# Routing and expert stage of a mixture-of-experts layer in one block, with slots ordered by when their tile is surely full

## The chip, the cores and the metric

One core of a Trainium2 chip. The metric is device time in microseconds (us) of one execution of the whole kernel. PE is TensorE, DVE VectorE, ACT ScalarE, POOL GpSimd and SP the engine that issues most transfers.

## The reference

Four residual blocks on x (32 graphs of 256 nodes, 128 features): a gated graph network, a state-space block, a graph convolution, and a mixture of experts. The change is in the last two:

```python
x = x + _L1_gnn_ref(_layernorm(x, axis=-1), adj, L1_gnn_weight, L1_gnn_bias)
x = x + _L1_ffn_ref(_layernorm(x, axis=-1), L1_ffn_router_w, L1_ffn_w1, L1_ffn_w2, L1_ffn_w3)
...
logits = flat @ router_w.T
probs = jax.nn.softmax(logits, axis=-1)
topk_probs, topk_idx = jax.lax.top_k(probs, TOP_K)
...
h = jax.nn.silu(h1) * h3
y = jnp.einsum('neh,ech->nec', h, w2)
out = jnp.einsum('ne,nec->nc', gates, y)
```

There are 8 experts with 341 hidden units, and each of the 8192 tokens goes to its best two; their gates are renormalised.

## The kernel before

The tokens lie in 64 tiles of 128, in 16 steps of four tiles. Every engine has its own written program inside a block; engines meet only through semaphores, and at the end of a block all of them meet at a barrier. Every stage is unrolled.

The routing block (`dispatch_phase`) runs rounds. In round i, step i is normalised and scaled, step i-1 multiplied with its adjacency (`p_agg`, L1640), step i-2 with the weight (`p_out`, L1648) and added on DVE, step i-3 normalised again, and later rounds transpose it (L1654) and make its logits (L1666). Two steps are a group of eight tiles, so there are eight groups. In round 2n+7 DVE picks the two experts of each token of group n (L1581 to L1596) with ACT's two Exps between; in round 2n+8 PE ranks the tokens in two matmuls (L1660, L1661), and DVE computes gates and addresses (L1602 to L1612). Then POOL scatters the group's eight tiles, one indirect transfer each (L1462), into a buffer in DRAM that has a region for each expert. On DVE nearly every small operation waits for the one before (`then`). After the last group DVE makes the table of slots (`Slots.piece`, L1291 to L1305), in the order of the experts, and the low halves of the weights w1 and w3 (L1626): a weight is split into a high and a low part, and one product is three matmuls (L87 to L89). ACT makes the high parts (L1501). The block ends when the 64 scatters have landed.

The expert block (`expert_phase`) works through slots; a slot is one tile of 128 tokens of one expert. There are two passes, for the first and the second choice, with 71 slots each. Per tick i, slot i is multiplied with w1 and w3 (L87 to L89, into `p_h1` and `p_h3`), ACT takes the Silu (L1766), DVE multiplies (L1800); slot i+2 is transposed (L1841), copied (L1774) and split (L1804); slot i-2's product is transposed (L1845, L1770); slot i-4 gets its second product (L1855) and DVE adds it with its gate to the tile (L1810). POOL sends the tile on (L1752 to the buffer of the second pass, L1750 to the output). SP loads slots (L1741) into 12 buffers `xg`, as far ahead as buffers are free. PE reads a slot's expert from the table `words`. In the first pass, DVE makes the table of the second pass in four pieces, one every four ticks.

Of the kernel before, what the change touches and what calls it, by code (L numbers as in the profile page):

```python
# [21 lines left out]
P = 128  # L22
# [1247 lines left out]

class Slots:
# [4 lines left out]
    def __init__(self, nc, ctx):  # L1276
        def sb(name, shape):
            return ctx.enter_context(nc.sbuf_tensor("slots_" + name, shape, F32))
        self.slot_no, self.tiles, self.ends = sb("no", [P, PASS]), sb("tiles", [P, TOPK, EX]), sb("ends", [P, TOPK, EX])
        self.past, self.part = sb("past", [P, PASS, EX]), sb("part", [P, PASS, EX])  # L1280
        self.exp_f, self.first = sb("exp_f", [P, PASS]), sb("first", [P, PASS])
# [35 lines left out]
def dispatch_phase(nc, w, X, norm, dinv, rows, source, words, filled, pad_at, nothing, slots, experts, adjT_dram, sorted_dram, eye):  # L1317
# [13 lines left out]
    END = STEPS + DEST + 1  # L1331
    w1, w3, w2 = experts
    with ExitStack() as ctx:
# [28 lines left out]
        count = sb("count", [P, TOPK, EX])  # L1362
        tiles_i = sb("tiles_i", [P, TOPK, EX], I32)
# [4 lines left out]
        p_log = ph.psum("p_log", [P, T, EX])  # L1368
        p_rank = ph.psum("p_rank", [P, KE, TG + 1])
        names = ("w_in bias_in picks_in early cleared bases_in carried logs1_done rough1_done norm1_ready xs_by_dve stats2_done mv2_done logs_done rough_done "  # L1370
                 "scale_ready shift_ready xs_ready agg_done aggT_ready out_done biased updated "
                 "xn2_ready xT2_done xT2_ready log_done log_ready chain gaps_ready ex_ready ranked dest_ready gates_ready "
                 "w_hi w_split scattered nothing_ready counted padded tokens_in")
        q = {s: sem(s) for s in names.split()}
        adjT_in = [sem(f"adjT_in{p}") for p in range(ADJ)]
        w_loaded = [sem(f"w_loaded{k}") for k in range(3)]
        block = ctx.enter_context(nc.Block(no_gpsimd_drain=True))
        weights = [(w["w1T"], w1), (w["w3T"], w3)]
        raw = [wk.lo[:, :, 0:H].bitcast(F32) for _, wk in weights]
        W_STEP = (STEPS, STEPS + 2)  # L1380
# [13 lines left out]
        def pad_run(eng, experts_):  # L1394

            for e in experts_:
                at = eng.value_load(pad_at[0:1, e:e + 1], min_val=0, max_val=EX * REGION - P)
                eng.dma_start(sorted_dram[0][bass.ds(at, P)], nothing[:]).then_inc(q["padded"], 16)

        @block.sync  # L1400
        def _(sp):
# [24 lines left out]
            sp.wait_ge(q["counted"], 1)  # L1426
            pad_run(sp, range(0, EX, 2))
            sp.wait_ge(w_loaded[2], 16 * len(CH))
            sp.wait_ge(q["padded"], 16 * (TOPK + EX))

        @block.gpsimd
        def _(pool):
# [6 lines left out]
            pool.tensor_copy(rows[:, :, HOME[1]].bitcast(I32), token_i[:]).then_inc(q["tokens_in"], 1)  # L1439
            pool.wait_ge(q["nothing_ready"], 1)  # L1440
# [3 lines left out]
            for i in range(END + 1):  # L1444
# [10 lines left out]
                n, half = group(i - DEST)  # L1455
                if n is not None and half == GROUP - 1:
                    pool.wait_ge(q["dest_ready"], 2 * (n + 1))
                    pool.wait_ge(q["gates_ready"], 2 * (n + 1))
                    pool.wait_ge(q["xn2_ready"], TG * (n + 1))
                    pool.wait_ge(q["tokens_in"], 2)  # L1460
                    for t in range(n * TG, (n + 1) * TG):
                        pool.indirect_dma_start(sorted_dram[0], bass.IndirectOffsetOnAxis(ap=dest[:, 0, t:t + 1], axis=0), rows[:, t], None,  # L1462
                                                bounds_check=ROWS - 1, oob_is_err=False).then_inc(q["scattered"], 16)
            pool.wait_ge(q["scattered"], 16 * NT)

        @block.scalar
        def _(act):
# [5 lines left out]
            for i in range(END):  # L1473
# [12 lines left out]
                if live(f):  # L1486
# [3 lines left out]
                    act.activation(logits[:, n % 2, half * T:(half + 1) * T], p_log[:], ACT.Copy).then_inc(q["log_ready"], 1)  # L1490
# [20 lines left out]
                n, half = group(i - PICK)  # L1511
                if n is not None and half == GROUP - 1:
                    need(act, q["gates_ready"], 2 * n)
                    act.wait_ge(q["gaps_ready"], 2 * n + 1)
                    act.activation(ex[:], gap[:], ACT.Exp).then_inc(q["ex_ready"], 1)
                    act.wait_ge(q["gaps_ready"], 2 * n + 2)
                    act.activation(e2[:], m2[:], ACT.Exp).then_inc(q["ex_ready"], 1)
            act.wait_ge(q["counted"], 1)
            pad_run(act, range(1, EX, 2))

        @block.vector
        def _(dve):
# [10 lines left out]
            revw = rev[:].rearrange("p (a e) -> p a e", a=1).broadcast_to(full)  # L1533
            dve.wait_ge(q["rough1_done"], 1)
# [7 lines left out]
            for i in range(END):  # L1542
# [29 lines left out]
                n, half = group(i - PICK)  # L1572
# [49 lines left out]
            for piece in range(Slots.PIECES):  # L1622
                slots.piece(dve, 0, piece, source, words, then)
# [322 lines left out]
```

## Time and profile before

| what | value |
|---|---|
| median of 3 runs | 1097.49 us (1097.17 to 1101.68) |
| profiled execution | 1096.82 us, span 1095.1 us |
| busy: PE, DVE, ACT, POOL | 970.5, 769.1, 671.3, 503.7 us |
| routing block | from 644 to 776 us of the span |
| expert block | from 779 us on, first product at 783.87 |

Times in the rows are microseconds from the start of the span unless ns is said. A row of the timeline is start, duration, engine, line, operation, output from inputs, count, and in brackets the idle time before it with what ended it. An engine's busy time doesn't tell what bounds a stage: the stages have different limits.

### The profile page before, as it was taken

How to read it: one execution, taken by the hardware profiler on the slowest of the kernel's cores; microseconds unless marked ns; L12 is line 12 of the kernel's file. 1: busy time of each engine (PE TensorE's matmuls, PEld its weight loads, DVE VectorE, ACT ScalarE, POOL GpSimd, SP SyncE). 2: the span in 40 equal slices, each digit the busy share in tenths (PEclk: the TensorE clock that was granted, in tenths of full speed). 3: DMA queues.
4: the chain of work that ended last, by engine and by line, in shares of the span. 5: the costliest groups of instructions: out<-in, count | busy, mean ns of one | idle time of the engine just before them, and what ended most of it. 6: DMA issues, size and time to landing. Idle time of an engine off the chain costs nothing. (4 is left out here: it accounts for less than half of the span.)

```text
span 1095.1 us, 23331 instructions
## 1 busy us (share of the span) xinstructions
PE 970.5 (89%) x6792; PEld 855.9 (78%) x6792; DVE 769.1 (70%) x2044; ACT 671.3 (61%) x1451; POOL 503.7 (46%) x512
## 2 busy tenths in 40 slices
PE   4999999999999578999999959873399999799997
PEld 3988988998898335766766848762399999799997
DVE  5777877787776668999999758988265555355553
ACT  4566556546655469888898628871255555355553
POOL 5232223222321027877778544667244444244454
PEclk9999999999999799999999989975699999899999
DMA  5311221131110022233333039724345443333331
GB/s 182 98 49 49 67 77 48 48 96 48 48 38 1 25 82 78 78 78 78 78 78 65 14 98 313 224 96 139 93 134 146 123 125 108 87 95 97 96 96 49
DMA packets 82408, 99.15 MB, mean 91 GB/s; under 512 B 9243, under 2 KB 68258, under 8 KB 82186
## 3 DMA queue, kind: packets, MB, share of 16 engines
q1 hardware_dynamic: 72122, 74.24, 24.9%
q0 software_dynamic: 8752, 21.25, 5.6%
q10 hardware_dynamic: 1440, 2.50, 0.7%
q8 instruction: 48, 0.79, 0.3%
q14 instruction: 46, 0.38, 0.1%
HBM read 72.33 MB, written 27.02 MB: 91 GB/s over the span
## 5 line engine op out<-in xcount | busy, mean ns | idle before, releaser
L1855 PE MATMUL e_p_y<-w,e_gT 128*128 (+1 forms) x852 | 118.2, 275 | 0.0
L1800 DVE TENSOR_TENSOR e_g<-e_sl,e_p_h 128x342 f32<-128x342 f32 x142 | 72.6, 511 | 61.9 <-ACT e_sl L1766 53.2
L1752 POOL DMA_INDIRECT sorted_scratch<-e_xg x71 | 69.0, 972 | 91.2 <-DVE e_xg L1810 86.9
L1770 ACT ACTIVATE e_gT<-e_p_gx 128x384 f32<-128x384 f32 x142 | 69.6, 490 | 64.4 <-PE e_p_gx L1845 64.4
L1750 POOL DMA_INDIRECT out<-e_xg x71 | 68.9, 970 | 87.3 <-DVE e_xg L1810 79.9
L1766 ACT ACTIVATE e_sl<-e_p_h 128x342 f32<-128x342 f32 x142 | 64.9, 457 | 70.0 <-PE e_p_h L89 70.0
L1855 PEld LDWEIGHTS e_p_y<-w,e_gT 128*128 128x128 f32 (+1 forms) x852 | 106.1, 191 | 0.4 <-issue 0.4
L87 PE MATMUL e_p_h<-w_hi,e_xT_hi 128*128 x284 | 104.9, 369 | 1.5 <-DVE e_g L1800 0.8
L1804 DVE TENSOR_TENSOR e_xT_lo<-e_p_gx,e_xT_hi 128x128 fp32r<-128x128 f32 x142 | 41.4, 292 | 84.6 <-ACT e_xT_hi L1774 84.0
L1011 DVE SCALAR_TENSOR_TENSOR m_c<-m_p_x,m_vecs,m_c 128x506 f32<-128x506 f32 (+2 forms) x144 | 95.5, 735 | 3.8 <-ACT m_c L875 3.8
L88 PE MATMUL e_p_h<-w_lo,e_xT_hi 128*128 x284 | 92.6, 326 | 0.0
L89 PE MATMUL e_p_h<-w_hi,e_xT_lo 128*128 x284 | 92.4, 326 | 0.0
L1462 POOL DMA_INDIRECT sorted_scratch<-rows,c_dest x64 | 65.9, 1029 | 32.6 <-issue 17.7
L1841 PE MATMUL e_p_gx<-eye,e_xg 128*128 128x128 f32 x142 | 39.8, 281 | 34.3 <-DMA e_xg<-sorted_scratch 34.3
L1845 PE MATMUL e_p_gx<-eye,e_g 128*128 128x128 f32 (+1 forms) x426 | 69.6, 272 | 0.0
L1175 PE MATMUL m_p_zY<-m_xs,m_skip 128*64 128x256 f32 x240 | 65.7, 386 | 1.8 <-ACT m_zs L921 1.8
L1176 PE MATMUL m_p_zY<-m_W,m_xdt 128*64 128x256 f32 x240 | 64.9, 379 | 0.0
L1042 DVE TENSOR_TENSOR m_W<-m_dec,m_p_hG 128x1536 f32<-128x1536 f32 x32 | 54.6, 1747 | 6.2 <-ACT m_dec L940 3.6
L838 POOL TENSOR_TENSOR m_cum<-m_cum,m_never 128x1024 f32<-128x1024 f32 x16 | 37.9, 2369 | 43.5 <-DMA m_cum<-cum_scratch 43.5
L87 PEld LDWEIGHTS e_p_h<-w_hi,e_xT_hi 128*128 128x128 f32 x284 | 55.3, 195 | 2.7 <-issue 2.5
L88 PEld LDWEIGHTS e_p_h<-w_lo,e_xT_hi 128*128 128x128 f32 x284 | 55.4, 195 | 0.0
L380 ACT ACTIVATE g_nm_hi<-g_p_nmp 128x512 fp32r<-128x512 f32 x16 | 9.6, 598 | 74.6 <-PE g_p_nmp L89 74.6
(387 smaller groups left out, 3277.6 us busy)
## 6 DMA issues: line engine op xcount, KB each, us to landing
e_xg<-sorted_scratch SPq DMA_DIRECT2D x142, 130.0 KB, 2.1
m_cum<-cum_scratch SPq DMA_DIRECT2D x16, 1024.0 KB, 7.8
g_adjT<-in_adjT SPq DMA_DIRECT2D x16, 512.0 KB, 3.9
g_adj<-in_adj SPq DMA_DIRECT2D x16, 512.0 KB, 5.0
c_adjT<-in_adjT SPq DMA_DIRECT2D x16, 512.0 KB, 6.7
x_tokens<-in_x SPq DMA_DIRECT2D x16, 256.0 KB, 5.0
sorted_scratch<-nothing SPq DMA_DIRECT2D x2, 1040.0 KB, 9.6
sorted_scratch<-nothing SPq DMA_DIRECT2D x12, 130.0 KB, 3.0
```

The source lines that it names most:

```text
L87: pe.matmul(out, lhsT.hi, rhs.hi, start=start, stop=False)
L88: pe.matmul(out, lhsT.hi, rhs.lo, start=False, stop=False)
L89: return pe.matmul(out, lhsT.lo, rhs.hi, start=False, stop=stop)
L1011: dve.scalar_tensor_tensor(out=out, in0=x, scalar=vecs[:, k * TAPS + tap:k * TAPS + tap + 1], in1=out, op0=ALU.mult, op1=ALU.add).then_inc ...
L1175: pe.matmul(p_to[p0:p0 + HD, k, l0:l0 + N], skip[:, k, p0:p0 + HD], xs[:, v % 3, k, l0:l0 + N], start=True, stop=False)
L1462: pool.indirect_dma_start(sorted_dram[0], bass.IndirectOffsetOnAxis(ap=dest[:, 0, t:t + 1], axis=0), rows[:, t], None, bounds_check=ROWS - ...
L1750: sent = pool.indirect_dma_start(out_dram, home, xg[:, b, RES:RES + P], None, bounds_check=NT * P - 1, oob_is_err=False)
L1752: sent = pool.indirect_dma_start(sorted_dram[1], home, xg[:, b], None, bounds_check=ROWS - 1, oob_is_err=False)
L1770: act.activation(gT[:, c % D3], p_gx[i % 2][:, 0:len(CH)], ACT.Copy).then_inc(q["gT_ready"], 1)
L1800: dve.tensor_tensor(g[:, i % D3], sl[:, i % 2], p_h3[i % 2][:, 0:HP], ALU.mult).then_inc(q["g_ready"], 1)
L1845: last = pe.transpose(p_gx[i % 2][0:r, k, :], g[:, c % D3, h0:h0 + r], eye[:])
L1855: last = pe.matmul(p_y[d % 2][:, 0:P], gT[0:r, d % D3, k], w2k[:, bass.ts(e, P)], start=k == 0, stop=k == len(CH) - 1)
```

## The change

The two blocks become one, `routed_phase`. What is new in it:

- The slots of the first pass are ordered by segments, a segment being the tiles of one expert that become full with one group; the last segment holds the tiles that are only partly filled. SP loads slot u as soon as the groups are sent after which the u-th tile of this order is certain to be full.
- DVE makes the table twice: for the first 32 slots after five groups, and for all slots after the eighth. Either time it computes each segment's end, finds the segment of each slot with one slot on each partition, and two small matmuls on PE (`lines`) turn the columns into a row.
- The rounds run to 18 as before; the picks, gates and addresses of groups 6 and 7 stand between the first ticks of the expert stage on DVE, their Exps on ACT, with the loads of tables that this takes, and their rankings on PE. The low halves of the weights come ahead of the ticks, and w3's high part one round earlier.
- POOL sends group 7's tiles between the first slots' tiles.
- There are 16 gather buffers instead of 12, in the memory of the tokens X; the PSUM banks of the routing serve the ticks. The second products of the first eight slots use one bank, those behind two. The fillers of partly filled regions (`pad`) are written by SP between its loads, and one bank is cleared at the start of the block.

```diff
+GROUPS_ = NT // (2 * T)
+EARLY_GROUPS, EARLY = 5, 32
...
+    LAST_GROUP = GROUPS_ - 1
+    FULL_LOOP = 2 * (LAST_GROUP - 2) + GROUP + DEST
...
+    XG, D3 = 16, 3
+    TURN, TURN_G, DOWN = 2, 2, 4
...
+    FULL_SLOTS = NT - EX + 1
+    ONE_BANK = 8
+    PADS_FROM, PADS2_FROM = XG + 4, XG + 16
...
+        floats = X[:].rearrange("p t d -> p (t d)")
...
+        p_h1, p_h3 = p_agg, p_out
...
+            sp.dma_start(seg_look[:, 1], spread(w["segment_expert"])).then_inc(q["experts_in"], 16)
...
+            groups_seen = 0
+            for t in filter(on, range(TICKS)):
+                k, u, b, n = slot(t)
+                if u == 0 and not k:
+                    sp.wait_ge(q["table_ready"], 1)
+                    sp.wait_ge(q["xs_ready"], scaled(STEPS - 1, False))
+                    sp.wait_ge(q["xs_by_dve"], scaled(STEPS - 1, True))
+                    sp.wait_ge(q["biased"], STEPS)
+                if not k:
+                    while groups_seen < min(GROUPS_, -(-u // TG) + 1):
+                        sp.wait_ge(group_sent[groups_seen], 16 * TG)
+                        groups_seen += 1
+                    if u == EARLY:
+                        sp.wait_ge(q["table_ready"], 2)
+                    if u == FULL_SLOTS:
+                        sp.wait_ge(q["padded"], 16 * (TOPK + EX))
+                    if u == PADS_FROM:
+                        sp.wait_ge(q["counted"], 1)
+                    if PADS_FROM <= u < PADS_FROM + EX:
+                        pad(0, u - PADS_FROM)
...
+                need(sp, scattered[b], 16 * n)
...
+            for t in filter(on, range(TICKS)):
+                k, u, b, _n = slot(t)
+                pool.wait_ge(q["y_ready"], upto_tick(t))
...
+                if not k and u % 2 == 0 and u // 2 < TG:
+                    if u == 0:
+                        group_known(LAST_GROUP)
+                    send_tile(LAST_GROUP * TG + u // 2)
...
+            for i in range(FULL_LOOP):
+                routing(i)
+                if picked(i) is not None:
+                    exponentials(picked(i))
+            routing(FULL_LOOP)
+            for i in range(-TURN, TICKS + TURN_G):
+                if i == -1:
+                    routing(FULL_LOOP + 1)
+                if i == 0:
+                    exponentials(LAST_GROUP - 1)
+                    act.preload_act_table(ACT.Silu)
+                if i == 1:
+                    routing(FULL_LOOP + 2)
+                tick(i)
+                if i == 3:
+                    act.preload_act_table(ACT.Exp)
+                    exponentials(LAST_GROUP)
+                    act.preload_act_table(ACT.Silu)
...
+                if n < LAST_GROUP:
+                    then(dve.tensor_copy(reached[:, n], p_rank[:, 0:EX, TG]))
...
+            def whole_tiles(lines, segs):
+                if lines == EARLY_GROUPS:
+                    dve.wait_ge(q["agg_done"], STEPS)
+                    dve.wait_ge(q["bases_in"], 16)
+                    dve.wait_ge(q["experts_in"], 16)
+                    dve.wait_ge(q["slot_p_ready"], 1)
+                    then(dve.tensor_scalar(tile_no[:, 0], bases[:, 0:EX], 1.0 / P, None, ALU.mult))
+                    then(dve.memset(seg_n[:, SEGS:SEGS + 1], float(NT)))
+                then(dve.tensor_scalar(tiles_i[:, 0:lines], reached[:, 0:lines], 7, None, ALU.arith_shift_right))
+                then(dve.tensor_copy(tile_no[:, 1:1 + lines], tiles_i[:, 0:lines]))
+                flat = tile_no[:].rearrange("p g e -> p (g e)")
+                then(dve.tensor_tensor(seg_n[:, 0:segs], flat[:, EX:EX + segs], flat[:, 0:segs], ALU.subtract))
+            def segment_ends(n):
+                then(dve.tensor_tensor_scan(out=seg_end[:, 0:n], data0=ones[:, 0:n], data1=seg_n[:, 0:n], initial=0.0, op0=ALU.mult, op1=ALU.add))
+                then(dve.tensor_tensor(seg_start[:, 0:n], seg_end[:, 0:n], seg_n[:, 0:n], ALU.subtract))
+                flat = tile_no[:].rearrange("p g e -> p (g e)")
+                m = min(n, SEGS)
+                then(dve.tensor_tensor(seg_look[:, 0, 0:m], flat[:, 0:m], seg_start[:, 0:m], ALU.subtract))
+                if n > SEGS:
+                    then(dve.tensor_scalar(seg_look[:, 0, SEGS:n], seg_start[:, SEGS:n], -1.0, float(EX * PASS), ALU.mult, ALU.add))
+            def slot_columns(n):
+                then(dve.tensor_scalar(seg_in[:, 0:n], seg_start[:, 0:n], slot_p[:, 0:1], None, ALU.is_le))
+                then(dve.scalar_tensor_tensor(out=seg_in[:, 0:n], in0=seg_end[:, 0:n], scalar=slot_p[:, 0:1], in1=seg_in[:, 0:n], op0=ALU.is_gt, op1=ALU.mult))
+                inside = seg_in[:, 0:n].rearrange("p (a s) -> p a s", a=1).broadcast_to([P, 2, n])
+                then(dve.tensor_tensor(seg_pick[:, :, 0:n], seg_look[:, :, 0:n], inside, ALU.mult))
+                then(dve.tensor_reduce(of_slot[:], seg_pick[:, :, 0:n], AX.X, ALU.add))
+                dve.tensor_tensor(of_slot[:, 0:1], of_slot[:, 0:1], slot_p[:, 0:1], ALU.add).then_inc(q["cols_ready"], 1)
+            def slot_lines(k, n, source_line, words_line):
+                dve.wait_ge(q["lines_done"], k + 1)
+                then(dve.tensor_scalar(source_line, p_lines[k][:, 0], float(P), None, ALU.mult))
+                exp_f = slots.exp_f[0:1, 0:n]
+                then(dve.tensor_copy(exp_f, p_lines[k][:, 1]))
+                quad = exp_f.rearrange("p (u j) -> p u j", j=QUAD)
+                for j in reversed(range(QUAD - 1)):
+                    then(dve.scalar_tensor_tensor(out=quad[:, :, j], in0=quad[:, :, j + 1], scalar=float(EX), in1=quad[:, :, j], op0=ALU.mult, op1=ALU.add))
+                dve.tensor_copy(words_line, quad[:, :, 0]).then_inc(q["table_ready"], 1)
...
+            for i in range(FULL_LOOP - 1):
+                routing(i)
+                if picked(i) is not None:
+                    first_choice(picked(i))
+                    second_choice(picked(i))
+                if due(i) is not None:
+                    gates(due(i))
+                    addresses(due(i))
+            whole_tiles(EARLY_GROUPS, EARLY_GROUPS * EX)
+            segment_ends(EARLY_GROUPS * EX)
+            slot_columns(EARLY_GROUPS * EX)
+            routing(FULL_LOOP - 1)
+            slot_lines(0, EARLY, early_source[:], early_words[:])
+            gates(due(FULL_LOOP - 1))
+            addresses(due(FULL_LOOP - 1))
+            low_parts()
+            tick(-2)
+            tick(-1)
+            first_choice(LAST_GROUP - 1)
+            tick(0)
+            second_choice(LAST_GROUP - 1)
+            tick(1)
+            gates(LAST_GROUP - 1)
+            addresses(LAST_GROUP - 1)
+            tick(2)
+            first_choice(LAST_GROUP)
+            tick(3)
+            second_choice(LAST_GROUP)
+            tick(4)
+            gates(LAST_GROUP)
+            tick(5)
+            addresses(LAST_GROUP)
+            final_counts()
+            tick(6)
+            whole_tiles(GROUPS_ + 2, SEGS)
+            tick(7)
+            segment_ends(SEGS + 1)
+            tick(8)
+            slot_columns(SEGS + 1)
+            tick(9)
+            tick(10)
+            slot_lines(1, PASS, source[0:1, 0], words[0:1, 0])
+            tick(11)
+            second_ends()
+            for i in range(12, TICKS + DOWN):
+                tick(i)
...
+                    need(pe, q["y_ready"], o if o < ONE_BANK or o - 1 < ONE_BANK and o % 2 == 0 else o - 1)
...
+            for i in range(FULL_LOOP):
+                if i == FULL_LOOP - 1:
+                    pe.wait_ge(q["p_g_clear"], 1)
+                    lines(0, EARLY)
+                routing(i)
+            routing(FULL_LOOP)
+            for i in range(-TURN, TICKS + DOWN):
+                if i == -1:
+                    routing(FULL_LOOP + 1)
+                if i == 0:
+                    pe.wait_ge(q["aggT_ready"], STEPS)
+                    pe.wait_ge(q["updated"], NT)
+                    pe.wait_ge(q["w_split"], 2)
+                    pe.wait_ge(q["w_hi"], 6)
+                    pe.wait_ge(q["table_ready"], 1)
+                if i == 2:
+                    ranks(LAST_GROUP - 1)
+                if i == DOWN:
+                    pe.wait_ge(w_loaded[2], 16 * len(CH))
+                if i == 5:
+                    ranks(LAST_GROUP)
```

## Rows read from the trace of the kernel before

**Rows 1.** Busy time by stretch: stretch, length, PE, PEld, DVE, ACT, POOL, clock, DMA.
```profile
700.00:730.00 30.00, 24.00 (x154) 21.32 (x153) 26.93 (x147) 24.61 (x69) 21.80 (x23) 0.94 0.53 175
...
746.00:782.00 36.00, 3.57 (x17) 3.24 (x15) 19.82 (x56) 1.95 (x4) 23.78 (x22) 0.50 0.34 116
...
790.00:930.00 140.00, 139.62 (x1088) 138.24 (x1087) 75.98 (x214) 76.16 (x205) 64.17 (x66) 1.00 0.43 127
```

**Rows 2.** Chain that ended last, two neighbouring pieces: start, length, what.
```profile
860.83 0.67 PE e_p_y L1855 x6
862.88 0.67 PE e_p_y L1855 x6
```

**Rows 3.** Waits from 746 to 784: who waited for whom, total, times, longest.
```profile
PE e_p_gx L1841 <- DMA e_xg<-sorted_scratch: 28.7, 2, 28.1
```

**Rows 4.** Timeline, end of the routing block and first product.
```profile
761.71 5.97 DVE L1626 TENSOR_TENSOR w_lo<-w_lo,w_hi 128x2728 fp32r<-128x2728 f32 x2
...
763.01 2.60 POOL L1462 DMA_INDIRECT sorted_scratch<-rows,c_dest  x1 [0.30 <-issue]
...
775.22 0.97 POOL L1462 DMA_INDIRECT sorted_scratch<-rows,c_dest  x1 [0.30 <-issue]
...
783.87 0.65 PE L87 MATMUL e_p_h<-w_hi,e_xT_hi 128*128 x1 [0.35 <-issue]
```

**Rows 5.** Timeline, rounds 17 and 18: group 5's picks, gates and addresses.
```profile
734.20 0.19 DVE L1581 TENSOR_REDUCE c_m<-c_logits 128x8 f32<-128x64 f32 x1
734.42 0.23 DVE L1582 TENSOR_TENSOR c_gap<-c_logits,c_m 128x64 f32<-128x64 f32 x1
...
737.22 1.12 PE L1654 MATMUL c_p_xT<-eye,rows 128*128 128x128 f32 x4 [2.98 <-ACT c_xT L1485]
...
737.62 0.18 DVE L1596 COPY c_hot<-c_upto 128x16 f32<-128x16 f32 x1
...
738.37 0.21 DVE L1602 TENSOR_REDUCE c_z<-c_ex 128x8 f32<-128x64 f32 x1
...
740.27 0.17 DVE L1612 CAST rows<-c_dest_f 128x8 int32<-128x8 f32 x1
```

**Rows 6.** Timeline, start of the routing block.
```profile
648.79 0.43 SPq L1413 DMA_DIRECT2D c_restart<-in_restart  x1
...
657.00 1.97 PE L1640 MATMUL c_p_agg<-c_adjT,c_xs 128*128 128x256 f32 x8 [2.34 <-issue]
```

**Rows 7.** Timeline of DVE, two chained operations 72 elements wide.
```profile
825.10 0.22 DVE L1297 TENSOR_TENSOR slots_first<-slots_no,slots_first 128x72 f32<-128x72 f32 x1
825.36 0.23 DVE L1298 SCALAR_TENSOR_TENSOR slots_first<-slots_exp_f,slots_first 128x72 f32<-128x72 f32 x1
```

**Rows 8.** Groups from 782 on: line, operation, count, busy, mean ns, idle before.
```profile
L1766 ACT ACTIVATE e_sl<-e_p_h 128x342 f32<-128x342 f32 x142 | 64.9, 457 | 70.0 <-PE e_p_h L89 70.0
...
L1804 DVE TENSOR_TENSOR e_xT_lo<-e_p_gx,e_xT_hi 128x128 fp32r<-128x128 f32 x142 | 41.4, 292 | 84.6 <-ACT e_xT_hi L1774 84.0
```

**Rows 9.** Timeline of DVE around tick 12, with a piece of the table between.
```profile
808.41 0.34 DVE L1810 SCALAR_TENSOR_TENSOR e_xg<-e_p_y,e_xg 128x128 f32<-128x128 f32 x1
...
810.24 0.51 DVE L1800 TENSOR_TENSOR e_g<-e_sl,e_p_h 128x342 f32<-128x342 f32 x1
...
811.22 0.51 DVE L1800 TENSOR_TENSOR e_g<-e_sl,e_p_h 128x342 f32<-128x342 f32 x1
```

**Rows 10.** Timeline of ACT, the load of a table and what follows.
```profile
644.20 1.28 ACT L1468 ACT_TABLE_LOAD   x1 [4.47 <-PEq L101]
...
645.49 0.35 ACT L1470 ACTIVATE c_logs<-norm,c_eps 128x64 f32<-128x64 f32 x1
```

**Rows 11.** Chain from 783 to 795, the same product at two times.
```profile
784.52 0.28 PE e_p_h L88
...
793.80 0.16 PE e_p_h L88
```

**Rows 12.** Timeline, a scatter beside DVE's picks.
```profile
748.93 1.00 POOL L1462 DMA_INDIRECT sorted_scratch<-rows,c_dest  x1 [0.31 <-issue]
```

More of the change, by code:

```diff
@@ L1379, in dispatch_phase @@
         raw = [wk.lo[:, :, 0:H].bitcast(F32) for _, wk in weights]
[L1380 removed]
+        W_STEP = (STEPS, STEPS + 1)
         def live(s):
@@ L1392, in group, with due, picked, on @@
             return (n, half) if live(s) else (None, None)
[L1394 to L1398, printed above, removed]
+        def due(i):
+            n, half = group(i - DEST)
+            return n if half == GROUP - 1 else None
+        def picked(i):
+            n, half = group(i - PICK)
+            return n if half == GROUP - 1 else None
+        def on(t):
+            return 0 <= t < TICKS and t % (RUN + DRAIN) < RUN
+        def upto_tick(t):
+            return sum(on(v) for v in range(t + 1))
+        def turns(t):
+            return sum(on(v + TURN) or on(v - TURN_G) for v in range(-TURN, t + 1))
+        def slot(t):
+            o = upto_tick(t) - 1
+            return o // RUN, o % RUN, o % XG, o // XG
+        def sends(p, slots_):
+            return len(range(p, slots_, XG))
         @block.sync
@@ L1541, in _, with routing @@
             dve.wait_ge(q["norm1_ready"], 2)
-            for i in range(END):
+            def routing(i):
                 u, c = i - OUT, i - NORM2
@@ new lines, in second_ends, with low_parts @@
+            def second_ends():
+                then(dve.tensor_copy(filled[:], seg_end[:, SEGS - 1:SEGS]))
+                then(dve.tensor_tensor(tiles[:, 1], tile_no[:, GROUPS_ + 2], tile_no[:, 0], ALU.subtract))
+                then(dve.tensor_tensor_scan(out=ends[:, 1], data0=ones[:, 0:EX], data1=tiles[:, 1], initial=0.0, op0=ALU.mult, op1=ALU.add))
+            def low_parts():
+                for n, (_, dst) in enumerate(weights):
+                    dve.wait_ge(q["w_hi"], 4 + n + 1)
+                    dve.tensor_tensor(dst.lo[:, :, 0:H], raw[n], dst.hi[:, :, 0:H].bitcast(F32), ALU.subtract).then_inc(q["w_split"], 1)
@@ L1655, in _ @@
                     last.then_inc(q["xT2_done"], 1)
[L1656 to L1661 removed]
+                if due(i) is not None and due(i) < LAST_GROUP - 1:
+                    ranks(due(i))
                 if live(f):
@@ new lines, in ranks, with lines @@
+            def ranks(n):
+                need(pe, q["dest_ready"], 2 * n)
+                pe.wait_ge(q["carried"], n + 1)
+                pe.matmul(p_rank.rearrange("p a b -> p (a b)"), ones[:], upto[:, n % 2].rearrange("p a b -> p (a b)"), start=True, stop=False)
+                pe.matmul(p_rank[:, :, 0:TG], before[:], hot[:, n % 2, :, 1:TG + 1], start=False, stop=True).then_inc(q["ranked"], 1)
+            def lines(k, n):
+                pe.wait_ge(q["cols_ready"], k + 1)
+                if k:
+                    pe.wait_ge(q["counted"], 1)
+                for c in range(2):
+                    last = pe.matmul(p_lines[k][:, c], of_slot[:, c:c + 1], eye[:, 0:n], start=True, stop=True)
+                last.then_inc(q["lines_done"], 1)
```

449 lines of the change are left out of this document (208 added, 241 removed).

## The prediction, made before the change was run

> **What bounds the kernel now.** I read the busy times by stage first [rows 1]. In the steady part of the expert stage TensorE is busy 139.62 of 140 us at full clock, so a slot costs what its matmuls cost; the chain that ended last shows it as a row of second products spaced 862.88 - 860.83 = 2.05 us [rows 2]. Nothing off TensorE shortens that stretch. The stretch from 746 to 782 is the opposite: TensorE is busy 3.57 of 36 us, at half clock, VectorE 19.82, GpSimd 23.78 [rows 1]. The waits of that stretch say what TensorE waits for: 28.1 us once, for the first gathered tile [rows 3]. The timeline says why that tile is late [rows 4]: GpSimd issues the last of the 64 scatters of tokens at 775.22, the block ends, the barrier follows, ScalarE loads the Silu table, and the first expert product stands at 783.87, 7.7 us after that scatter's end. VectorE was done with its weight halves at 761.71 + 5.97 = 767.68. So the end of routing is set by GpSimd's queue of scatters and the barrier, while the first slots' tiles have long been full: in the issue order group 2 is the third of eight groups of eight sends.
>
> **What the change does to it.** No matmul of an expert slot is removed: 142 slots, 2.05 us each, stay, and so does the gap between the two passes. What can be won is the time TensorE stands still before the first slots. In the merged block SP asks for group n only for slots that need it: slot 0 needs one group sent, slots 1 to 8 two, and the last group only from slot 49 on. That leaves VectorE as the engine that sets the start, in its written order, so I add up its instructions from one fixed point: the end of group 5's picks, 737.62 + 0.18 = 737.80 [rows 5].
>
> *Ahead of that point.* Each group's `addresses` gets one more chained small operation, five of them by then. Chained small operations follow each other at 734.42 - 734.20 = 0.22 us [rows 5], and VectorE is busy 26.93 of 30 us in the rounds [rows 1], so I let all five count: 1.1. SP issues one more spread load ahead of the third adjacency tile; the third aggregation waited 2.34 us for something other than an engine [rows 6], so I let the issue count, at the 0.43 us of the spread load just ahead [rows 6]: 0.4. Together 1.5; bounds 0 and 1.5. The memset of one PSUM bank falls in VectorE's idle wait at the start.
>
> *From there to the first product.* (a) `whole_tiles`, `segment_ends`, `slot_columns` over 40 segments: 13 operations at 0.22 to 0.26 (the pitch of 72-wide ones, 825.36 - 825.10 [rows 7]): 3.1. (b) `routing(18)`: 738.37 - 737.80 = 0.6 [rows 5]. (c) `slot_lines`, six at 0.22: 1.3. (d) gates and addresses of group 5: 740.27 + 0.17 - 738.37 = 2.1, with the added one 2.3 [rows 5]. (e) `low_parts`, moved ahead of the slots: 6.0 [rows 4]. (f) the low half of slot 0's tokens: 0.3 [rows 8]. Sum 13.6, so slot 0's product can start at 737.8 + 1.5 + 13.6 = 752.9, 31 us before 783.87. Waits the sum leaves out, and their cover: TensorE's `lines` waits for the columns, and queued behind it are step 14's transposes, group 5's ranking and step 13's logits, which began at 737.22; VectorE could begin the addresses behind them 2.2 us later (740.44 less their own 1.0) [rows 5]. Begun near 742.8, they end near 745.0, and VectorE reaches (d)'s addresses near 745.4. Were that cover gone, about 1 us. The first tiles are asked for when (c) ends, 744.3; the whole way from the last scatter's end over barrier and load to the first product took 7.7 us [rows 4], so the tiles are in before (e) ends at 752.6. ScalarE converts w3 one round earlier, in a round whose results wait behind (a).
>
> *From there to the end of tick 11.* Here VectorE carries routing and slots at once. Routing work left: two groups' picks, 2 x 3.6 (734.20 to 737.80 [rows 5]); two groups' gates and addresses, 4.4; final counts 0.7; the table over 73 segments, 15 operations at 0.26 and three at 0.22, 4.6; one low half, 0.3: 17.2. Slot work: when VectorE is behind, one whole tick takes 811.22 - 810.24 = 0.98 [rows 9]; eight such, and four without the 0.34 of the last step, 10.4. Sum 27.6. To this come waits that the trace cannot show, where VectorE stands: ScalarE's Exp of group 6 comes before its first Silu, with a table load of 1.28 [rows 10] and the Silu itself, 0.46 [rows 8], about 2.2 with the handover; group 7's Exp costs two more loads and the two Exps ahead of slot 4's Silu, of which 1.5 shows; and the first products, at half clock (0.28 instead of 0.16 us [rows 11]), and group 6's ranking in front of slot 2 make VectorE wait some 2 us more. I take 6; below it can't be less than the 2.2, above I put 13 (the first rival). Tick 11 then ends at 752.9 + 27.6 + 6 = 786.5. Before, VectorE's step of that tick stood at 808.41 + 0.34 = 808.75 [rows 9]. Gain 22.2 us. From there on both run at 2.05 us a slot.
>
> A rule that speaks against the change stands in the Trainium skill, "ScalarE: Activation LUTs", What ACT_TABLE_LOAD costs: every switch of the set costs a drain of 1.38 us beside the load, 2.66 in all. The one load here with work queued behind it ended at 645.48, and the activation began at 645.49 [rows 10]: the load agrees, the drain does not show, with nothing running ahead of it. By the page the three switches of the start would cost up to 4.1 us more, and the gain would be 18.
>
> *Other queues.* GpSimd: group 5's sends, then group 6's, then slots and group 7's eight tiles in turn, 24 sends in the first 16 ticks. At 0.97 + 0.31 = 1.28 us a send, also beside VectorE's picks [rows 12], that is 30.7 us against about 40; `group_known` behind slot 0's send waits for group 7's addresses (end of tick 5), one tick after slot 0 is ready, and behind it are only sends. 16 gather buffers instead of 12 leave ten ticks from a slot's send to the need of its buffer. SP: slot 20's load stands behind `counted`, long before it is due. The one-bank second products of slots 0 to 7 wait for the step of the slot before, which VectorE does a tick earlier. The slots of the new order number the same, and all weights lie in SBUF, so the order costs TensorE nothing. Between the passes SP passes four more waits, 0.2 us at most.
>
> The sum is made against the profiled execution, 1096.82 us with a span of 1095.1. The median of the runs shown is 1097.49. Against that: 1097.5 - 22.2 + 0.2 = 1075.5.
>
> **Rivals.** (1) *The clock stays low.* TensorE runs at 1.2 GHz from 746 on [rows 1], and in the start ticks it waits for VectorE again and again. If it stayed at that level to tick 11, a tick would cost 2.05 x 0.28 / 0.16 = 3.6 instead of my mean of 33.6 / 12 = 2.8; eight ticks with a second product, 6.4 us: 1082. For it: every tick has a pause. Against it: at 783.87 the products began at half clock and were at 0.16 us by 793.80 [rows 4, 11], and in the rounds, 24.00 us busy of 30, the clock was 0.94 [rows 1]. (2) *Handovers in series.* VectorE's scattered pieces, ScalarE's Exps and TensorE's rankings wait for each other in every tick: another 1 us in each of 12, 1087.5. For it: in the old tail, 746 to 782, the same alternation left TensorE idle nine tenths of the time [rows 1]. Against: slots give each engine other work. (3) *VectorE packs better than I think:* only 2.2 of waiting and nothing lost ahead, 27.5 won, 1070. (4) *The change doesn't do what it says:* SP still comes to the first load late, because one of its waits (all tokens scaled, all biased, a group sent) ends near the last scatter. Then only the barrier's 7 to 8 us less the 6 of waits are won, 1095. Against it: SP's program asks for group 7 only at slot 49. (5) *GpSimd becomes the bound, and the kernel slower.* Two sends took 2.60 us beside `low_parts` instead of 0.97 [rows 4]. Were sends stretched by VectorE's scattered two-input operations all through pass 0, at 2.60 + 0.31 = 2.9 us each the 79 sends of the pass take 229 us where the start ticks and 59 more slots take 34 + 121 = 155: 74 later, 1150. It decides from (155 + 22) / 79 = 2.2 us a send on. Against it: beside picks the pitch stayed 1.31 or less [rows 12], and beside the slots a scatter takes 0.97. The Trainium skill, "SBUF — State Buffer", Who interferes with whom, calls this an exclusive lock on the shared port for a whole VectorE instruction; the two long sends agree, and by that rule only long operations hurt.
>
> **How the numbers follow.** Forecast (1070 to 1081): 0.55. Clock low: 0.15. Serial handovers: 0.08. Better packing: 0.07. No effect: 0.08. GpSimd bound, or another wait that eats more than the gain: 0.07. One measurement of this kernel can tell about 0.5%, 5.5 us. Faster than 1092: the first four, 0.85; same 0.08; slower 0.07. The range takes the forecast, the clock and most of the two around them: 1067 to 1090; forecast alone 1070 to 1081.
>
> **What would show it.** In the changed trace: the first expert product near 753 and no barrier before it; VectorE nearly without idle from 738 to 786, TensorE with pauses there; three table loads of 1.28 us around the first slots; the twelfth slot some 22 us earlier than now; 2.05 us a slot from there on; sends at 1.28 us. Wrong would make me: tick 11 ending past 792, a pause of TensorE after slot 12 inside a pass (gather buffers, a group not sent), or a step in pitch above 2.05.

## The result and the profile after

The changed kernel takes 1073.77 us (median of 4 runs, 1071.04 to 1074.96), the kernel before 1098.05 us in the runs beside it: a ratio of 0.9768, 95% interval 0.9753 to 0.9783, 24.3 us less. The forecast was 1075.5 us in a range of 1067 to 1090. The profiled execution took 1073.01 us with a span of 1071.2.

First the busy times by stretch of the changed kernel, with the columns of [rows 1]: from the rounds of routing to the steady slots.

```profile
700.00:730.00 30.00, 24.16 (x151) 21.31 (x151) 27.07 (x146) 24.22 (x71) 20.46 (x22) 0.94 0.57 182
741.00:755.00 14.00, 9.06 (x43) 8.40 (x44) 12.73 (x40) 3.55 (x11) 9.02 (x7) 0.50 0.41 113
755.00:786.00 31.00, 26.77 (x182) 25.06 (x181) 24.54 (x100) 17.18 (x43) 22.14 (x23) 0.93 0.52 155
786.00:908.00 122.00, 122.00 (x957) 120.98 (x956) 66.83 (x189) 66.15 (x177) 63.85 (x66) 1.00 0.49 144
```

The stretch of 36 us in which TensorE was busy 3.57 [rows 1] is gone. The rounds and the steady part are as they were. Between them lie 14 us in which VectorE is busy 12.73 and TensorE, at half clock, 9.06 with the tail of the routing, and 31 us in which VectorE and TensorE both work. The timeline of the start says the same (L1775 ends the picks, L1853 is `low_parts`, L1870 a low half, L1866 the product of halves, L1876 VectorE's last step of a slot, L1544 SP's loads).

```profile
740.54 0.18 DVE L1775 COPY c_hot<-c_upto 128x16 f32<-128x16 f32 x1
...
746.69 31.66 SPq L1544 DMA_DIRECT2D x_tokens<-sorted_scratch  x17
...
747.73 5.90 DVE L1853 TENSOR_TENSOR w_lo<-w_lo,w_hi 128x2728 fp32r<-128x2728 f32 x2
753.55 0.28 DVE L1870 TENSOR_TENSOR c_xT_lo<-c_p_gx,c_xT_hi 128x128 fp32r<-128x128 f32 x1
...
754.71 0.65 PE L87 MATMUL c_p_agg<-w_hi,c_xT_hi 128*128 x1 [0.92 <-DVE c_xT_lo L1870]
...
758.34 0.51 DVE L1866 TENSOR_TENSOR x_tokens<-x_tokens,c_p_out 128x342 f32<-128x342 f32 x1 [2.15 <-ACT x_tokens L1665]
...
785.37 0.34 DVE L1876 SCALAR_TENSOR_TENSOR x_tokens<-c_p_log,x_tokens 128x128 f32<-128x128 f32 x1
```

The first product stands at 754.71, before at 783.87 [rows 4]; VectorE's step of tick 11 at 785.37, before at 808.41 [rows 9]: 23.04 earlier. The first tile is asked for at 746.69, 28 us before the last scatter of tokens was issued before [rows 4]. The chain that ended last again shows one second product a slot, spaced 2.05:

```profile
790.71 0.67 PE c_p_log L2023 x6
792.76 0.67 PE c_p_rank L2023 x6
```

The sends of GpSimd (L1562 tokens, L1595 slots); two long ones stand beside `low_parts`:

```profile
748.62 2.94 POOL L1562 DMA_INDIRECT sorted_scratch<-rows,c_dest  x1 [3.45 <-DVE rows L1796]
751.87 2.61 POOL L1562 DMA_INDIRECT sorted_scratch<-rows,c_dest  x1 [0.30 <-issue]
754.78 0.97 POOL L1562 DMA_INDIRECT sorted_scratch<-rows,c_dest  x1 [0.30 <-issue]
...
774.80 0.97 POOL L1595 DMA_INDIRECT sorted_scratch<-x_tokens  x1 [0.30 <-DVE x_tokens L1876]
```

Slot 0's send waits 5 us behind group 6's, and nobody waits for it: from 786 to 908 TensorE is busy 122.00 of 122 us.

One caution ahead of the experiments. The load of a table that opens the block began at 644.20 in the profile before [rows 10] and at 646.79 in this one, though nothing ahead of it was changed; in the twelve other profiles below it lies between 642.41 and 648.03. So I measure starts from the end of group 5's picks (VectorE's copy into `hot`) in the same profile, the prediction's fixed point; both columns are starts in us after it. One of e2's ten executions took 3356.93 us and counts as slow; the ratios are of fast ones.

| kernel | first product | step of tick 11 | time, us | ratio to before, interval |
|---|---|---|---|---|
| before | 46.07 | 70.61 | 1098.05 | |
| changed | 13.99 | 44.65 | 1073.77 | 0.9768 (0.9753 to 0.9783) |
| changed, again | 13.99 | 45.64 | 1072.93 | 0.977 (0.975 to 0.979) |
| e1 routing first | 26.83 | 52.53 | 1079.98 | 0.9848 (0.9815 to 0.988) |
| e2 six groups | 29.38 | 62.79 | 1093.41 | 0.9952 (0.9938 to 0.9967) |
| e3 fill at the start | 13.99 | 48.84 | 1078.13 | 0.9833 (0.979 to 0.9877) |
| e4 fill later | 13.99 | 45.90 | 1074.73 | 0.9791 (0.9759 to 0.9824) |
| e6 one half on GpSimd | 17.45 | 50.43 | 1079.14 | 0.9826 (0.9804 to 0.9849) |
| e7 and TensorE reordered | 17.15 | 48.42 | 1077.71 | 0.9814 (0.9795 to 0.9834) |
| e8 both on GpSimd | 11.35 | 43.00 | 1082.38 | 0.9859 (0.9837 to 0.9881) |
| e9 choices first | 13.99 | 42.76 | 1071.45 | 0.9766 (0.9748 to 0.9785) |
| e10 warm | 15.74 | 48.40 | 1075.34 | 0.9798 (0.9779 to 0.9816) |
| e11 choices, order | 13.98 | 44.67 | 1073.42 | 0.9782 (0.9763 to 0.9801) |
| e12 table spread | 13.98 | 41.90 | 1073.35 | 0.9766 (0.975 to 0.9783) |

### The profile page after: what moved, and what is told of

It is laid out like the page before. It is cut to its first block and busy times, and to the rows that moved or that the text cites. A ratio compares the mean times of both kernels' runs of the same rounds, so it can differ in the third digit from the quotient of the medians.

```text
span 1071.2 us, 23371 instructions
## 1 busy us (share of the span) xinstructions
PE 970.1 (91%) x6800; PEld 855.0 (80%) x6800; DVE 770.1 (72%) x2072; ACT 673.2 (63%) x1453; POOL 504.2 (47%) x513
## 3 DMA queue, kind: packets, MB, share of 16 engines
q1 hardware_dynamic: 72842, 74.81, 26.5%
## 5 line engine op out<-in xcount | busy, mean ns | idle before, releaser
L1866 DVE TENSOR_TENSOR x_tokens<-x_tokens,c_p_out 128x342 f32<-128x342 f32 x142 | 72.5, 511 | 56.4 <-ACT x_tokens L1665 51.5
L1665 ACT ACTIVATE x_tokens<-c_p_agg 128x342 f32<-128x342 f32 x142 | 64.9, 457 | 71.2 <-PE c_p_agg L89 70.5
L1593 POOL DMA_INDIRECT out<-x_tokens x71 | 68.9, 970 | 86.0 <-DVE x_tokens L1876 70.8
L1595 POOL DMA_INDIRECT sorted_scratch<-x_tokens x71 | 69.0, 972 | 59.7 <-DVE x_tokens L1876 47.1
L1562 POOL DMA_INDIRECT sorted_scratch<-rows,c_dest x64 | 66.1, 1033 | 37.9 <-DVE rows L1796 20.8
L2023 PE MATMUL c_p_log<-w,x_tokens 128*128 (+1 forms) x450 | 62.8, 275 | 0.0
L87 PE MATMUL c_p_agg<-w_hi,c_xT_hi 128*128 x142 | 58.2, 410 | 2.1 <-DVE c_xT_lo L1870 0.9
L2023 PEld LDWEIGHTS c_p_log<-w,x_tokens 128*128 128x128 f32 (+1 forms) x450 | 56.1, 191 | 0.3 <-issue 0.2
L2023 PE MATMUL c_p_rank<-w,x_tokens 128*128 (+1 forms) x402 | 56.0, 275 | 0.0
L936 ACT ACTIVATE m_dec<-m_cum,table 128x256 f32<-128x256 f32 x128 | 52.9, 496 | 0.2
L1870 DVE TENSOR_TENSOR c_xT_lo<-c_p_xT,c_xT_hi 128x128 fp32r<-128x128 f32 x71 | 20.7, 291 | 43.4 <-ACT c_xT_hi L1673 43.3
L2023 PEld LDWEIGHTS c_p_rank<-w,x_tokens 128*128 128x128 f32 (+1 forms) x402 | 50.1, 191 | 0.2 <-issue 0.2
```

Of the source, the lines that this page charges most:

```text
L87: pe.matmul(out, lhsT.hi, rhs.hi, start=start, stop=False)
L1593: sent = pool.indirect_dma_start(out_dram, home, xg[:, b, RES:RES + P], None, bounds_check=NT * P - 1, oob_is_err=False)
L1595: sent = pool.indirect_dma_start(sorted_dram[1], home, xg[:, b], None, bounds_check=ROWS - 1, oob_is_err=False)
L1665: act.activation(sl[:, i % 2], p_h1[i % 2][:, 0:HP], ACT.Silu).then_inc(q["sl_ready"], 1)
L1866: dve.tensor_tensor(g[:, i % D3], sl[:, i % 2], p_h3[i % 2][:, 0:HP], ALU.mult).then_inc(q["g_ready"], 1)
L2023: last = pe.matmul(p_y(o), gT[0:r, d % D3, k], w2k[:, bass.ts(e, P)], start=k == 0, stop=k == len(CH) - 1)
```

## The experiments

All start from the changed kernel.

**e1: interleaving undone.**

```diff
-            tick(-2)
-            tick(-1)
-            first_choice(LAST_GROUP - 1)
-            tick(0)
-            second_choice(LAST_GROUP - 1)
...
+            for n in (LAST_GROUP - 1, LAST_GROUP):
+                first_choice(n)
+                second_choice(n)
+                gates(n)
+                addresses(n)
             final_counts()
...
+            for i in range(-TURN, 7):
+                tick(i)
```

ScalarE's Exps, TensorE's rankings and the sends of both groups likewise stand ahead of the slots.

> Undoes the interleaving alone: one block and the early slot table stay, but groups 6 and 7 are routed to the end (picks, Exps, ranking, gates, addresses, their sixteen sends) before the first slot's products. Theory (VectorE's written order sets the start; what is won is that TensorE has slots to do while VectorE routes): VectorE does 12.3 us of routing (two times 3.6 picks and 2.2 gates and addresses, 0.7 counts) plus some 3 us of waits for Exp and ranking ahead of the first product, which then stands some 15 us later than the 754.7 of the changed kernel, near 770; the twelve start ticks then run near 2.05 us, tick 11 ends near 795 instead of 785.7: 9 us later, 1083. Rival (the block's end, the barrier and the wait for the last scatter were all of the loss): the time of the changed kernel, 1074 within 2.

The first product came 12.8 us later than in the changed kernel, tick 11 7 to 8, the time 6 to 7. So the theory holds, with 7 instead of 9: interleaving is worth some 7 of the 24 us. The other 17 come with what e1 leaves in, the single block without the barrier and the slots asked for by group; how they divide among these no run shows. The start ticks are shorter here (25.7 instead of 30.7 from first product to tick 11), which pays 5 us of the later start back.

**e2: one more group asked for.** Slot 0 asks for one group in the changed kernel. When its load is issued there (746.69), the sends of five groups have been issued, the last of them at 744.19; with six asked for, the load waits for group 5 as well.

```diff
-while groups_seen < min(GROUPS_, -(-u // TG) + 1):
+while groups_seen < min(GROUPS_, max(6, -(-u // TG) + 1)):
```

> Undoes the slots' claim on early groups alone, in its least form: SP asks for group 5's eight sends too before slot 0's load, everything else as in the changed kernel. Theory (the first tile is early only because its groups were sent long ago, and VectorE stands still at slot 0's low half until the tile is there): group 5's last send ends near 761.8 in the changed kernel, and from a last send over load, transpose and halves to the first product there are some 5 us: first product near 767 instead of 754.7, 1074 + 12 = 1086. Rival (the rest of the start has enough slack, since VectorE has other work): less than 4 us.

The time rose by 19.6 us, and the timeline shows why: group 5's last send, the load, the transposition after a wait of 16.50, the first product.

```profile
760.43 0.97 POOL L1562 DMA_INDIRECT sorted_scratch<-rows,c_dest  x1 [0.30 <-issue]
...
763.97 16.01 SPq L1544 DMA_DIRECT2D x_tokens<-sorted_scratch  x15
...
766.12 0.47 PE L2006 MATMUL c_p_gx<-eye,x_tokens 128*128 128x128 f32 x1 [16.50 <-DMA x_tokens<-sorted_scratch]
...
769.37 0.63 PE L87 MATMUL c_p_agg<-w_hi,c_xT_hi 128*128 x1
```

Two sizes of my expectation were short. From the send's end at 761.40 to the first product it is 8.0 us, not 5: 2.6 until SP issues the load (the scatter has to land), 2.2 for the tile, 3.3 to the product. And the first product to slot 0's last step took 18.1 us instead of 14.8, with the clock at 0.66 instead of 0.85 (windows 769.4 to 787.5 here and 754.7 to 769.5 in the changed kernel). Asking only for what is surely full is no ornament: one group asked for too early takes four fifths of the gain. (The 7 us of e1 and these 19.6 overlap: both move the first product.)

**e3 and e4: the same 24 tiny operations at two places.**

```diff
+if i in FILL_TICKS:          # e3: ticks 5 to 10; e4: ticks 40 to 45
+    for _ in range(4):
+        then(dve.tensor_scalar(fill[:], fill[:], 1.0, None, ALU.mult))
```

> Adds four chained tiny operations to VectorE at the head of each of the ticks 5 to 10, 24 in all at 0.2 us, 4.8 us; they compute nothing. Theory (VectorE's written order sets the pace of the start ticks): nearly one to one, less what it idles in these ticks (some 2 us): 3 to 4.8 us later, 1077 to 1079. Rival (TensorE, or the handovers between engines, set the pace of these ticks): under 1.5 us.

> The same 24 chained tiny operations on VectorE, at the head of ticks 40 to 45. Theory (there TensorE sets the pace at 2.05 us a slot and VectorE has slack): no change, within 0.5 us. Rival (any work added to VectorE in the expert stage costs): as much as at the start, 3 to 5 us.

e3 and e4 are one program up to tick 5. Tick 11 came 2.9 us later in e3, slot 20's step 3.2, the time was 3.4 us more; the intervals of the two ratios overlap, so the profiles carry this reading. In e4 four of the operations take 0.78 us, the slots around them keep 2.04, and from tick 11 to the last step of the first pass it is 124.37 us, in the changed kernel's two profiles 124.40 and 124.60: they cost nothing. VectorE sets the pace of the start ticks up to its idle time, and TensorE does later.

**The changed kernel again.**

> The changed kernel once more, as the measure for the runs beside it, and to see how much of the start differs from execution to execution: whether the block begins at 646.8 us again or, as in the four experiments before (642.4 to 645.4), earlier; and whether TensorE's clock goes to its upper level after the second slot's products and stays there, or falls once more (1.2 to 1.5 us). 1072 to 1076.

The block began at 645.74. Both things the expectation asks for are seen: the offset of 2.6 us is of the size of the scatter, and here TensorE's clock fell again in ticks 2 and 3. The first matmul of slots 2, 3 and 4:

```profile
761.39 0.40 PE L87 MATMUL c_p_agg<-w_hi,c_xT_hi 128*128 x1
...
763.66 0.63 PE L87 MATMUL c_p_agg<-w_hi,c_xT_hi 128*128 x1
...
765.76 0.42 PE L87 MATMUL c_p_agg<-w_hi,c_xT_hi 128*128 x1
```

At 763.66 the engine stands at the lower level; in the first profile it had stayed at the upper. From first product to tick 11 that makes 31.65 us instead of 30.66, with the same program.

**e6, e7, e8: the low halves on GpSimd.** e6 moves w3's, between group 4's and group 5's sends; e7 also moves the table's matmuls on TensorE behind step 18 and step 15's logits behind slot 0's products; e8 keeps that order of TensorE and moves both halves, ahead of group 4's sends, and group 6's choices ahead of slot 0's product of halves.

```diff
-dve.tensor_tensor(dst.lo[:, :, 0:H], raw[n], dst.hi[:, :, 0:H].bitcast(F32), ALU.subtract)
+pool.tensor_tensor(dst.lo[:, :, 0:H], raw[n], dst.hi[:, :, 0:H].bitcast(F32), ALU.subtract)
```

> w3's low half goes from VectorE to GpSimd, between group 4's and group 5's sends; w1's stays. VectorE has 2.99 us less to do ahead of the first product. By the sum of the prediction, in which VectorE's instructions alone set the start, the first product and all after it come 3 us earlier: 1071. Rival (TensorE's own tail of the routing is close behind: step 15's logits end at 753.5 and slot 1's transposition stands behind them, so slot 1's low half can't be made before 754): under 1 us.

> As the run before, and TensorE's tail moved out of the way: the slot table's matmuls stand behind routing step 18 instead of ahead of it, and step 15's logits behind slot 0's products instead of ahead of slot 1's transposition. If the two limits of the start are VectorE's order and, just under it, TensorE's tail, then the 3 us come now: first product near 751.5 by the clock of the changed kernel's profile, 1071 to 1072. Rival (a third limit: the tile's arrival, or GpSimd's subtraction, 6.3 us at the 2.37 us that it takes for 1024 columns elsewhere in this kernel, stretched by VectorE beside it): under 1.5 us, with TensorE waiting for the tile or for GpSimd.

> Both low halves on GpSimd, ahead of group 4's sends; TensorE reordered as in the run before; VectorE does group 6's first choice ahead of slot 0's low half and its second choice ahead of slot 0's product of halves, so that it does not stand still there. Theory: 6 us less on VectorE, of which the first product gets some 3.5 and the end of the start ticks 4 to 5: 1069 to 1070. Rival (GpSimd's two subtractions slow VectorE's routing beside them, and groups 4 to 6 are sent 12 us later, so that slots wait for a group): slower than the changed kernel.

All three were slower, and my expectations for e6 and e7 had left the reason out. In e6 these rows stand beside each other:

```profile
747.80 5.98 POOL L1568 TENSOR_TENSOR w_lo<-w_lo,w_hi 128x2728 fp32r<-128x2728 f32 x1
...
747.55 6.65 DVE L1849 SCALAR_TENSOR_TENSOR c_exp_f<-c_exp_f 1x8 f32<-1x8 f32 x3
```

Three operations on eight elements of one partition, 0.56 us together in the changed kernel, took 6.65: VectorE stood still while GpSimd subtracted. In e8 it is one small cast, which stands through both subtractions:

```profile
734.27 11.88 POOL L1568 TENSOR_TENSOR w_lo<-w_lo,w_hi 128x2728 fp32r<-128x2728 f32 x2
...
734.48 11.71 DVE L1803 CAST c_dest<-c_dest_f 128x16 int32<-128x16 f32 x1
```

So the move costs VectorE 6.1 us (6.65 less 0.56) to save it 2.99. In e6 the first product came 3.5 us later, tick 11 4.8, the time rose 6.2; the last 1.4 I did not trace. With TensorE reordered, in e7, 0.3 us of the first product and 2.0 of tick 11 came back. In e8 the 11.8 us stand ahead of the fixed point (106.73 us from the block's table load to it, 94.89 in the changed kernel again), after it 2.6 are won, and the time rose 9.5. The Trainium skill, "SBUF — State Buffer", Who interferes with whom, has it that VectorE and GpSimd share a port pair under an exclusive lock. A VectorE instruction needs the pair if it has two inputs in SBUF and GpSimd reads SBUF, or if it runs in a two-port mode, as casts can; then the one that comes second is blocked, not slowed, for a whole instruction. These two rows agree, from the side of GpSimd; the long sends beside `low_parts` are the same from the other: two in the changed kernel (2.94 and 2.61 us), one in e6 and in e7 (2.97), where VectorE does one half, none above 1.5 in e8, where it does neither.

**e9, e11: the 2.15 us of VectorE's idle time filled.**

```diff
 first_choice(LAST_GROUP - 1)
-tick(0)
 second_choice(LAST_GROUP - 1)
+tick(0)
```

> Moves one piece on VectorE: group 6's second choice (1.8 us) ahead of the first slot's product of halves, into the 2.15 us in which VectorE stands still for ScalarE's table load and first Silu. Theory (VectorE's instructions and its idle time make the length of the start ticks): the end of tick 11 comes 1.8 us earlier, and TensorE no longer waits some 2 us for group 6's ranking ahead of slot 2; 1071.1 beside 1072.9 for the changed kernel. Rival (ScalarE's chain over Exp, load and Silu, or TensorE at the lower clock, sets the pace of ticks 0 to 3): under 0.5 us, the idle time only moves.

> The second choice ahead as in the first of these three runs, and TensorE's tail out of the way: the table's matmuls behind routing step 18, step 15's logits behind slot 0's products. VectorE's low halves then stand alone in front of the first product, which comes 0.9 us earlier, and slot 1's low half without its 0.3 us of waiting. With both, 2.1 to 2.7 us: 1070.2 to 1070.8. Rival: as for the first of the three.

In e9's profile the wait is gone and tick 11 comes 1.9 and 2.9 us earlier than in the two profiles of the changed kernel. In the times, 0.9766 beside 0.9768 and 0.977, nothing can be told; a gain of 2 us is 0.2%, so it stays open. e11's reordering of TensorE gave nothing: the first product is where it was, 0.87 us behind slot 0's low half, so it was not slot 1's transposition that held it. What fills these 0.87 us the rows don't say. Step 15's logits, moved behind slot 0's products, now hold up slot 1's, and VectorE waits 1.84 us for them, about what e11's tick 11 is behind e9's:

```profile
756.13 1.72 PE L1960 MATMUL c_p_log<-c_router,c_xT 128*128 128x8 f32 x8
...
759.79 0.51 DVE L1866 TENSOR_TENSOR x_tokens<-x_tokens,c_p_out 128x342 f32<-128x342 f32 x1 [1.84 <-PE c_p_out L89]
```

The clock from 752.5 to 770 was 0.75 here, in e9 0.86.

**e10: matmuls to raise the clock.**

```diff
+pe.wait_ge(q["aggT_ready"], STEPS)
+for _ in range(8):
+    pe.matmul(p_agg[0][:], weight[:], aggT[:, 0], start=True, stop=True)
 lines(0, EARLY)
```

> Adds eight matmuls of 512 columns on TensorE, whose result nothing reads, in the 7.1 us in which it waits for the slot table's columns; nothing else is changed. It prices the prediction's first rival, the low clock: in the changed kernel TensorE runs at half clock from about 731 on, through its tail of the routing and the first two to four slots. If the clock comes up and stays up, the tail ends some 1.5 us earlier and the first product 0.9 us (VectorE's low halves are in front of it then), and the first slots' ticks lose their slow matmuls: 1 to 2.5 us faster in all, 1070.5 to 1072. Theory of the prediction (VectorE sets the pace of the start, and the clock is nearly hidden behind it): under 1 us. If the eight matmuls delay the table's or the clock falls again in TensorE's next pause: no gain, or 1 us slower.

Not won but lost: 2.8 us at tick 11 against the changed kernel again; in the times the intervals touch. Two rows of windows, one before and one behind the first product:

```profile
739.00:752.50 13.50, 10.61 (x53) 7.02 (x51) 10.98 (x33) 3.57 (x10) 7.10 (x5) 0.87 0.32 98
752.50:770.00 17.50, 13.49 (x61) 12.70 (x62) 11.82 (x48) 8.40 (x19) 12.39 (x13) 0.62 0.58 170
```

The clock did come up (0.87 instead of 0.50), but VectorE had to wait 1.69 us for the table's matmuls behind them, and the clock was down again ahead of slot 0: eight matmuls of logits took 1.06 us at 746.05 and 1.87 at 749.50, with pauses of 1.12 and 0.95 between. TensorE, done with its tail earlier, then stood 2.41 us ahead of the first product and went on at the lower level:

```profile
746.05 1.06 PE L1960 MATMUL c_p_log<-c_router,c_xT 128*128 128x8 f32 x8
748.23 0.33 PE L2006 MATMUL c_p_gx<-eye,x_tokens 128*128 128x128 f32 x1 [1.12 <-DMA x_tokens<-sorted_scratch]
749.50 1.87 PE L1960 MATMUL c_p_log<-c_router,c_xT 128*128 128x8 f32 x8 [0.95 <-ACT c_logits L1638]
...
754.09 0.65 PE L87 MATMUL c_p_agg<-w_hi,c_xT_hi 128*128 x1 [2.41 <-DVE c_xT_lo L1870]
```

**e12: the second table spread,** two operations a tick over ticks 6 to 17 instead of whole pieces in 6 to 11, with one PSUM bank for sixteen second products, and e9's order.

> Group 6's second choice ahead, as before, and the second slot table (21 operations of 0.15 to 0.3 us, in ticks 6 to 11 of the changed kernel, where nearly all of VectorE's time is taken) spread at two operations a tick over ticks 6 to 17; the first sixteen second products instead of eight share one PSUM bank, since the table's bank is free later. Theory (VectorE's work sets the start ticks, and TensorE's 2.05 us a slot does as soon as VectorE has less than that to do): the ticks 6 to 11 of the changed kernel, 2.2 us each in the mean, come to 2.05, 1 to 1.3 us gained in all, and 1.9 to 2.9 by the second choice: 1069 to 1071. Rival (the one bank, in which a second product waits for VectorE's step of the slot before, sets these ticks): nothing gained in them, and ticks 12 to 19 now at more than 2.05 us as well, 1 us or more slower than the run with the second choice alone.

The ticks 9 to 11 took 2.05 us each, and tick 11 came 0.9 us earlier than in e9, as the theory has it; by slot 24 that was gone again (78.30 us behind the picks in e12, 77.93 in e9), with single steps of 2.2 to 2.6 from tick 12 on, as the rival has it for the later ticks. What VectorE gave, these took. Whether the one bank or the table's operations, which now stand there too, made them longer, the run doesn't show.

## Why the prediction was right, point by point

- *Ahead of the fixed point, 1.5 us:* 0.33 in the changed kernel's profile, 1.5 in the mean of its own and eleven of the others (all but e8), 95.10 us from the block's table load to the end of group 5's picks against 93.60 before. The mean agrees with the upper bound, but single executions differ by as much (93.93 to 95.95, and 97.29 in e7), and of the kernel before there is one.
- *From there to the first product, 13.6:* 13.99, in six programs within 0.01. VectorE's own part took 13.1 (753.83 less 740.72), each piece within 0.2 of its cost. The 0.88 us from there to the product stood in no term, so part of the agreement is luck.
- *To the end of tick 11, 33.6 (27.6 of work, 6 of waits):* 31.0 in one profile, 32.0 in the other of the same kernel. This is the term that was mis-sized: in the first profile VectorE's waits in the start ticks were 4.5 us, its work 26.5. Of the waits, 2.15 for the first Silu were as costed; the reload of the table, put at 1.5, shows at most as the 0.45 of tick 5. The 2 us for the products at half clock and group 6's ranking did not come in this profile, where VectorE has no wait above 0.1 between 758.34 and 771; other waits of 0.15 to 0.90, for ScalarE in ticks 7 to 10, came to 1.9.
- *2.05 us a slot from there:* so it was, with no pause of TensorE inside a pass.
- *Between the passes, +0.2:* from the first to the second transposition of pass 2 it is 1.22 us, before 1.04. But in the 13 us around it (914 to 927, before 937 to 950) TensorE's clock was 0.78 where it had been 0.69, and VectorE's steps there stand 24.06 us ahead of before's where the first transposition stood 23.01 ahead: 1.0 us that I had not counted, the 0.2 already taken off. In the changed kernel's second profile it is 0.5 (22.41 and 21.94), so this is in part chance.
- *The sum:* 22.0 predicted, 24.3 measured. For the two profiled executions: 22.2, plus 2.6 (start ticks), less 0.4 (first product), plus 1.2 (less lost ahead), less 2.6 (block begun later, by chance), plus 1.0 (pass 2) is 24.0; they differ by 1096.82 - 1073.01 = 23.81, and the 0.2 left I did not trace. By this pair the 2.3 us by which the forecast fell short are the start ticks first, the start of pass 2 second; the second profile gives 1.6 and 0.5 for these two, so their sizes are no firmer than that.
- *Rivals:* the clock did not stay low, yet in the second profile, where it fell once more, first product to tick 11 took 1.0 us more. Handovers in series did not come about. GpSimd was no bound: 1.28 us a send but for two. The interference named there is real all the same, and e6 and e8 show its price the other way round.
- *The table loads.* No pause beside a load shows with work directly ahead either:

```profile
756.23 0.21 ACT L1619 ACTIVATE c_e<-c_m 128x8 f32<-128x8 f32 x1 [1.07 <-DVE c_m L1764]
756.46 1.28 ACT L1685 ACT_TABLE_LOAD   x1
757.75 0.46 ACT L1665 ACTIVATE x_tokens<-c_p_agg 128x342 f32<-128x342 f32 x1
```

The Exp ends at 756.44, the load begins 0.02 later, and Silu follows its end by 0.01. The Trainium skill, "ScalarE: Activation LUTs", What ACT_TABLE_LOAD costs, has a drain of 1.38 us a switch beside the load. Here the trace differs, and it decides: 1.28 us a switch.

## What to carry to other kernels

Where one engine starves behind a stage that another ends, add up, instruction by instruction in written order, the engine that will feed it, from a fixed point that both traces have; that sum came within 0.4 us for the start, partly by luck, and within 2.6 for the mixed stretch. Ask of every early consumer which sends it really needs: one group asked for too early cost 19.6 of 24.3 us. Work of VectorE isn't made free by giving it to GpSimd where the two work side by side: measure whether the tiny operations beside it stretch.

## What the runs showed of the hardware

A GpSimd subtraction of 2728 columns (5.98 us) stopped VectorE wholly, down to an operation of eight elements (e6), and two of them in a row stopped one cast for 11.71 us (e8). TensorE's clock, 0.50 in its tail of the routing, differed in the first ticks from execution to execution and order to order (0.62 to 0.86 over 752.5 to 770, in the eight profiles whose first product stands between 753 and 756). Eight more matmuls ahead of the tail brought it to 0.87 over 739 to 752.5, yet the matmuls at 749.50 were already slow again.
